# Two of every 64 gathered tiles moved to SyncE and ScalarE, and quads of scatter products summed in one PSUM bank

## The edit

In the 12 looped rounds of each sum pass GpSimd gathers 62 tiles in place of 64. The last two slots are filled by SyncE (slot 62) and ScalarE (slot 63), row by row: each loads 16 row numbers into registers and issues 16 DMAs of one row (512 B), eight times a round. They start when the round before is multiplied. The row numbers are laid out in the set-up, with six more loads and four more VectorE operations on one partition. The last round of each pass is gathered by GpSimd alone, as before.

In all of the last attention pass, and in the last two groups (of 26) of the first, the four products of a quad are accumulated in one PSUM bank: a matmul of zeros clears all 512 columns, each tile's product is added at its offset from the quad's first destination (read into registers of TensorE), and VectorE adds the bank to `acc` in one instruction of 512 columns (and to `den` in another). In the last group of both passes the 0/1 matrices of a quad are built by one instruction in place of four.

```diff
+HW_SLOTS = (SLOTS - 2, SLOTS - 1)
+HW_SIDE = (32, 64)
+HW_BATCH = BATCHES - 1
+HW_STEP = P // BATCHES
+HW_LOAD = 16
+SUMS = (1, 2, 3)
...
+                        for m in range(2):
+                            nc.vector.scalar_tensor_tensor(hw_rel[m][:, :, :], hw_src[m][:, :, :], float(R),
+                                                           hw_t8[m][:, :, :], ALU.mult, ALU.add)
+                            nc.vector.scalar_tensor_tensor(hw_typ[m][:, :, :], hw_src[m][:, :, :], float(KT),
+                                                           hw_t2[m][:, :, :], ALU.mult, ALU.add)
...
+        hw_in = [sem(f"hw_in{m}") for m in range(2)]
+
+        def by_pool(n, k, last):
+
+            return BT - len(HW_SLOTS) if n in SUMS and k == HW_BATCH and not last else BT
+
+        def batches_before(n, k):
+
+            return sum((ROUNDS - 1) * by_pool(m, k, False) + by_pool(m, k, True) for m in range(n))
+
+        def gather_round(pool, n, table, width, used, before, q, last):
+            for k in range(BATCHES):
+                pool.wait_ge(idx_in[k], (n * ROUNDS + 1) * 16 + q * 16)
+                settle(pool)
+                pool.wait_ge(used, before + q * SLOT_QUADS + (k + 1) * (BT // QT))
+                settle(pool)
+                for j in range(k * BT, k * BT + by_pool(n, k, last)):
+                    nc.gpsimd.indirect_dma_start(
+                        out=rows[:, j, 0:width], out_offset=None, in_=table[:, :],
+                        in_offset=bass.IndirectOffsetOnAxis(ap=idx_slot[:, j:j + 1], axis=0),
+                    ).then_inc(rows_in[k], 16)
+
         def gather(pool, n, table, width, used, before):
 
 
-            with pool.Fori(0, ROUNDS) as q:
-                for k in range(BATCHES):
-                    pool.wait_ge(idx_in[k], (n * ROUNDS + 1) * 16 + q * 16)
-                    settle(pool)
-                    pool.wait_ge(used, before + q * SLOT_QUADS + (k + 1) * (BT // QT))
-                    settle(pool)
-                    for j in range(k * BT, (k + 1) * BT):
-                        nc.gpsimd.indirect_dma_start(
-                            out=rows[:, j, 0:width], out_offset=None, in_=table[:, :],
-                            in_offset=bass.IndirectOffsetOnAxis(ap=idx_slot[:, j:j + 1], axis=0),
-                        ).then_inc(rows_in[k], 16)
+            with pool.Fori(0, ROUNDS - 1) as q:
+                gather_round(pool, n, table, width, used, before, q, False)
+            gather_round(pool, n, table, width, used, before, ROUNDS - 1, True)
 
         def rows_there(engine, n, q, k):
 
-            engine.wait_ge(rows_in[k], (n * ROUNDS + 1) * 16 * BT + q * 16 * BT)
+            last = isinstance(q, int) and q == ROUNDS - 1
+            each = by_pool(n, k, False)
+            if last:
+                engine.wait_ge(rows_in[k], batches_before(n + 1, k) * 16)
+            else:
+                engine.wait_ge(rows_in[k], (batches_before(n, k) + each) * 16 + q * (16 * each))
+
+        def hw_rows(engine, kind, m, n, q, table, index_row, k):
+
+            if k == 0:
+                engine.wait_ge(multiplied, n * NQ + SLOT_QUADS + q * SLOT_QUADS)
+            for lo in range(k * HW_STEP, (k + 1) * HW_STEP, HW_LOAD):
+                _, at = nc.values_load_multi_w_load_instructions(
+                    index_row[m][0:1, bass.ds(q, 1), lo:lo + HW_LOAD].rearrange("o q e -> o (q e)"),
+                    engines=(kind,), min_val=0, max_val=table.shape[0] - 1,
+                    skip_runtime_bounds_check_because="a node's number and an edge's type, both bounded by the inputs")
+                for e in range(HW_LOAD):
+                    engine.dma_start(rows[lo + e:lo + e + 1, HW_SLOTS[m], 0:D],
+                                     table[bass.ds(at[e], 1), :]).then_inc(hw_in[m], 16)
+
+        def hw_rows_there(engine, n, q):
+
+            for landed in hw_in:
+                engine.wait_ge(landed, ((n - 1) * (ROUNDS - 1) + 1) * 16 * P + q * (16 * P))
...
+        def quad_base(g):
+
+            _, firsts = nc.values_load_multi_w_load_instructions(
+                quad_row[0:1, bass.ds(g, 1)], engines=(mybir.EngineType.DVE,), min_val=0, max_val=NP - QT * P,
+                skip_runtime_bounds_check_because="quad_row is the minimum of a node's number and NP - 512")
+            return firsts[0]
...
+        def into_quad(out, lhs, rhs, offs):
+
+            zeros = pick[0:1, 1:1 + QT, :].rearrange("o t c -> o (t c)")
+            nc.tensor.matmul(out, zeros[:, 0:out.shape[0]], zeros, start=True, stop=False)
+            for k in range(QT):
+                last = nc.tensor.matmul(out[:, bass.ds(offs[k], P)], lhs(k), rhs(k), start=False, stop=k == QT - 1)
+            return last
...
+                    if j == SLOT_QUADS - 1 and not isinstance(q, int):
+                        hw_rows_there(pe, n, q)
...
+                hw_of = {1: (tab_rel1, hw_rel), 2: (tab_rel2, hw_rel), 3: (tab_typ, hw_typ)}
+
                 def sp_rounds(sp, n, index):
                     with sp.Fori(0, LAST) as q:
                         for k in range(BATCHES):
+                            hw_rows(sp, mybir.EngineType.SP, 0, n, q, *hw_of[n], k)
                             rows_there(sp, n, q, k)
                             feed(sp, index, q + 1, k)
+
+                def act_rounds(act, n):
+                    with act.Fori(0, LAST) as q:
+                        for k in range(BATCHES):
+                            hw_rows(act, mybir.EngineType.Activation, 1, n, q, *hw_of[n], k)
...
+                def quad_wise(q):
+                    return not split or isinstance(q, int)
...
+                    if isinstance(q, int) and (q, b) == (ROUNDS - 1, 1):
+                        dve.wait_ge(multiplied, n * NQ + SLOT_QUADS - 1 + G * NC + j)
+                        nc.vector.tensor_tensor(
+                            s_mat[:, j % 2, :, :], iota[:, :].unsqueeze(1).to_broadcast([P, QT, P]),
+                            dst_rel[:, (G * NC + j) * QT:(G * NC + j + 1) * QT].unsqueeze(2).to_broadcast([P, QT, P]),
+                            ALU.is_equal).then_inc(s_ready, 1)
+                        return
...
+                    if quad_wise(q):
+                        base = quad_base(G * NC + j)
+                        if j == 0:
+                            rescale(first_col(G * NC))
+                        tile = G * GT + j * QT
+                        dve.wait_ge(multiplied, n * NQ + SLOT_QUADS + G * NC + j + 1)
+                        if split:
+                            dve.wait_ge(c["acc_added"], 1 + tile)
+                            at = acc[:, bass.ds(base, QT * P)]
+                            nc.vector.tensor_tensor(at, at, ps[:, j % 2, :], ALU.add).then_inc(c["acc_added"], QT)
+                            at = den[:, bass.ds(base, QT * P)]
+                            dve.wait_ge(added, n * NT + 2 * QT + tile)
+                            nc.vector.tensor_tensor(at, at, ps[0:H, 2 + j % 2, :], ALU.add).then_inc(added, QT)
+                        else:
+                            at = acc[:, bass.ds(base, QT * P)]
+                            dve.wait_ge(added, n * NT + 2 * QT + tile)
+                            nc.vector.tensor_tensor(at, at, ps[:, j % 2, :], ALU.add).then_inc(added, QT)
+                        return
...
+                        offs = quad_offsets(G * NC + j)
+                        pe.wait_ge(added, n * NT + (G * NC + j + 1) * QT)
+                        last = into_quad(ps[:, j % 2, :], lambda k: weighted[:, j % 2, k, :],
+                                         lambda k: s_mat[:, j % 2, k, :], offs)
+                        if split:
+                            last = into_quad(ps[0:H, 2 + j % 2, :], lambda k: e_e[:, b, j * QT + k, :],
+                                             lambda k: s_mat[:, j % 2, k, :], offs)
+                        last.then_inc(multiplied, 1)
+                        return
```

More of the change, by code:

```diff
@@ L89, in build @@
         acc = sb("acc", [P, NP])
-        den = sb("den", [H, NP])
+        low_rows = sb("low_rows", [P, NP])
+        den = low_rows[0:H, :]
+        hw_rel, hw_typ = ([low_rows[p:p + 1, m * ROUNDS * P:(m + 1) * ROUNDS * P].bitcast(i32)
+                           .rearrange("o (q e) -> o q e", e=P) for p in HW_SIDE] for m in range(2))
         rows = sb("rows", [P, SLOTS, W0])
@@ L98, in build @@
         base_row = sb("base_row", [1, NT], i32)
+        quad_row = sb("quad_row", [1, NQ], i32)
+        off_row = sb("off_row", [1, NT], i32)
         block_row = sb("block_row", [1, NT], i32)
@@ L139, in setup @@
                 dst_i = tmp("dst_i", [P, NT], i32)
-                dst_f = tmp("dst_f", [P, NT])
                 rel_i = tmp("rel_i", [P, NT], i32)
                 typ_i = tmp("typ_i", [P, NT], i32)
-                base_f = tmp("base_f", [P, NT])
                 base_i = tmp("base_i", [P, NT], i32)
@@ L150, in setup @@
                 w3t = tmp("w3t", [H * C3, D])
```

(48 more changed lines are left out.)

## The computation

```python
h = relu(layernorm(x)); x = x + gat(h, edges, W, att_src, att_dst, bias)            # 4 heads of 32
h = relu(layernorm(x)); x = x + rgcn(rgcn(h, w1, sl1, b1), w2, sl2, b2)             # 8 relations
h = relu(layernorm(x)); x = x + relu(sum_by_dst(typed(h[src], edge_type_2)) + h @ W_self.T + b_self)
h = relu(layernorm(x)); x = x + (gat(h, edges, 4 heads of 16) @ proj_W + proj_b)
# rgcn layer: xt = einsum('nd,rde->rne', x, W); msg = xt[rel, src]
#             relu(segment_sum(msg, dst) + x @ SW + b)
# gat: logits = leaky_relu(a_src[src] + a_dst[dst]); softmax over the edges of one dst;
#      out = segment_sum(h[src] * alpha, dst)
```

## The kernel as it stood

| What | Value |
|---|---|
| median of 3 runs | 5838.95 us (5836.38 to 5839.02) |
| the profiled execution, its span | 5830.51 us, 5828.7 us |
| busy share PE, DVE, ACT, POOL | 50%, 50%, 14%, 69% |
| first attention pass, 90 to 1180 us: POOL busy, gathers | 836.96 us, 831 |
| sum pass 1, 1398 to 2440 us: POOL busy, gathers | 784.99 us, 832 |
| sum pass 2, 2499 to 3530 us: POOL busy, gathers | 779.31 us, 826 |
| sum pass 3, 3576 to 4614 us: POOL busy, gathers | 784.48 us, 832 |
| last attention pass, 4660 to 5720 us: POOL, DVE, PE busy | 809.06, 669.38, 564.91 us |
| granted TensorE clock in the sum passes, in the last pass | 0.60, 0.57 |

### Profiler output for the unedited kernel

How to read it: one execution, slowest core, us unless ns; L and a number is a source line. 1 busy time by engine, 2 the same in 40 slices (tenths; PEclk the granted TensorE clock), 3 DMA queues, 4 the chain that set the end, 5 groups by cost and what they waited for, 6 DMA issues and landing times. The chain is left out here.

```text
span 5828.7 us, 75056 instructions
## 1 busy us (share of the span) xinstructions
PE 2892.7 (50%) x15242; PEld 2341.8 (40%) x15243; DVE 2937.9 (50%) x10441; ACT 817.8 (14%) x1684; POOL 4020.1 (69%) x4170
## 2 busy tenths in 40 slices
PE   4666666676333333743333335333333545555556
PEld 2444454443333333433333334333333434444445
DVE  4777777764333333433333335333333546666666
ACT  3222222222000000210000002000000322222220
POOL 3777777703777777567777775777777577777771
PEclk7777777788555555865555558555555655555655
DMA  3222222223222222522222222222222211111111
GB/s 92 55 54 54 54 53 54 53 71 140 54 53 54 53 54 53 190 77 53 53 53 53 53 53 82 53 53 53 53 53 53 52 30 30 29 30 29 30 30 33
DMA packets 266669, 332.15 MB, mean 57 GB/s; under 512 B 155082, under 2 KB 184906, under 8 KB 266378
## 3 DMA queue, kind: packets, MB, share of 16 engines
q0 software_dynamic: 133120, 249.04, 18.2%
q1 hardware_dynamic: 133274, 80.63, 4.6%
HBM read 259.44 MB, written 67.79 MB: 56 GB/s over the span
## 5 line engine op out<-in xcount | busy, mean ns | idle before, releaser
L617 POOL DMA_INDIRECT rows<-tab_rel,idx_slot x1664 | 1570.0, 943 | 779.3 <-issue 776.5
L617 POOL DMA_INDIRECT rows<-tab_gat,idx_slot x1664 | 1657.0, 996 | 620.6 <-issue 573.2
L723 PE MATMUL ps<-s_mat,rows 128*128 128x128 f32 x4992 | 1150.3, 422 | 1872.7 <-DMA rows<-tab_rel,idx_slot 1202.4
L723 PEld LDWEIGHTS ps<-s_mat,rows 128*128 128x128 f32 x4992 | 1065.1, 323 | 1961.9 <-issue 1890.6
L737 DVE TENSOR_TENSOR acc<-acc,ps 128x128 f32 x2496 | 720.2, 289 | 1889.7 <-PE ps L723 1605.9
L617 POOL DMA_INDIRECT rows<-tab_typ,idx_slot x832 | 785.0, 944 | 298.5 <-issue 297.9
L1455 PE MATMUL ps<-s_mat,g_weighted 128*128 128x128 f32 x3328 | 708.7, 379 | 243.5 <-DVE s_mat L637 194.4
L1455 PEld LDWEIGHTS ps<-s_mat,g_weighted 128*128 128x128 f32 x3328 | 611.6, 275 | 322.8 <-issue 224.0
L1428 DVE TENSOR_TENSOR acc<-acc,ps 128x128 f32 x1664 | 476.0, 286 | 124.2 <-PE ps L1459 20.7
L1373 ACT ACTIVATE g_dist<-ps,neg_p 128x512 f32<-128x512 f32 x416 | 286.0, 687 | 1467.1 <-PE ps L1318 1434.7
L730 DVE TENSOR_TENSOR s_mat<-ps,dst_rel 128x512 f32<-128x512 f32 x624 | 424.3, 684 | 86.2 <-issue 57.5
(11 more groups left out here) (186 smaller groups left out, 2342.3 us busy)
## 6 DMA issues: line engine op xcount, KB each, us to landing
rows<-tab_gat,idx_slot POOLq DMA_INDIRECT x1664
rows<-tab_rel,idx_slot POOLq DMA_INDIRECT x1664
tab_rel<-p_stage SPq DMA_DIRECT2D x50, 512.0 KB
tab_rel<-s_stage SPq DMA_DIRECT2D x50, 512.0 KB, 3.1
rows<-tab_typ,idx_slot POOLq DMA_INDIRECT x832
tab_typ<-s_stage SPq DMA_DIRECT2D x12, 512.0 KB, 2.9
g_dtm_i<-in_dst_row SPq DMA_DIRECT2D x52, 65.0 KB, 2.2
idx_slot<-idx_src SPq DMA_DIRECT2D x208, 4.0 KB, 1.7
```

The lines of the kernel that those rows point to most:

```text
L617: nc.gpsimd.indirect_dma_start(out=rows[:, j, 0:width], out_offset=None, in_=table[:, :], in_offset=bass.IndirectOffsetOnAxis(ap=idx_slot[ ...
L723: last = nc.tensor.matmul(ps[:, j % 2, k * P:(k + 1) * P], rows[:, j * QT + k, 0:D], s_mat[:, j % 2, k, :], start=True, stop=True)
```

## Measured

The kernel now needs 1.6% less time.

The changed kernel takes 5745.28 us (median of 4 runs, 5740.39 to 5746.20) beside 5837.66 us before: ratio 0.9839, 95% interval 0.9827 to 0.985. That is 92 us less; the forecast was 5741 us. The trace of each kernel is of one execution, which took 5740.39 us here and 5830.51 us before.

The account below looks back on a forecast made before the run. GpSimd's gathers, one every 1.24 us, were taken to pace the sum passes. From 5839 us, 89 went for gathers, 6 and 8 for quad-wise sums, and 5 came back for set-up: 5741 us, range 5715 to 5830.

Parts of the forecast that it names:

- The condition: Sum passes: SyncE and ScalarE each bring 128 rows in less than a round; issue, landing and last product within 77 us.
- The forecast's rival: Sum passes: a dynamic row costs SyncE 0.63 us, a round takes 91 us, time about 6250 us; slower had chance 0.14.
- expected -6 us: Last attention pass, some 12 quads behind the last gather: quad-wise sums save 0.5 us a quad, 6 us.
- a step of the forecast: Last attention pass: GpSimd goes on at 1.24 us a gather to its end, so quad-wise sums pay only behind the last gather.
- expected -8 us: First attention pass, where `den` has adds too: quad-wise sums save another 8 us.
- The step that failed: End of the first attention pass: quad-wise sums, with `den` adds saved too, were taken to shorten the time by 8 us.
- expected +5 us: Set-up: grows by about 5 us, from six issues and four one-partition operations.
- its large term: Sum passes: 2 gathers fewer in each of 12 rounds in 3 passes, 72 x 1.24 = 89 us, all on the path.
- two small ones: Quad-wise sums: 6 us saved in the last attention pass and another 8 in the first.

## Review

### Why the prediction was right, and which of its terms were not

**The main cause.** The kernel became 92 us faster because GpSimd, which sets the pace of the three sum passes with one gather every 1.25 us, issues 72 gathers fewer, and the two engines that took them over keep within its time. 72 x 1.25 = 90 us; the sum passes went from 3214.8 to 3124.7 us, 90.1 us. With this part of the change alone the sum passes took 3124.9 us and the kernel 80 us less (ratio 0.9863, interval 0.9847 to 0.988); with the other part alone it took what it took before (ratio 1.0001, 0.9992 to 1.0011). With the two tiles fetched by nobody it took 5747 us, ratio 0.984: their fetch costs nothing that can be measured.

**The condition was the forecast's weak point, and it held narrowly.** SyncE and ScalarE each had to bring their 128 rows of a round within GpSimd's 77 us. The forecast left 72 us of these for issuing, 0.56 us a row, and took 0.40 to 0.45 us a row with everything, 51 to 58 us. The 72 us were right: most rounds have 72 to 73 us between SyncE's first and last issue, and 5 us go for the landing, the last product and the next load. The cost was undersized. A row takes 0.40 us by itself and each load of sixteen row numbers 1.3 us, so ScalarE needs 59.8 us, 0.47 us a row. SyncE also feeds the indices, which this estimate left out: 16 rows with load and feed take it 8.7 us, and a round about 68 us. So some 5 us of slack were left and not the 14 to 21 of the forecast; with every row issued twice (0.73 us a pair) a round became 35.2 us longer and the kernel took 7055 us. The forecast's rival, a row at the 0.63 us at which a feed of 128 pieces follows the last, didn't come true: the issue of one row takes SyncE 0.225 us, that of a feed 0.49.

**The quad-wise sums in the last attention pass: expected -6 us, measured -15.9 us.** The forecast took 0.5 us off each of the 12 quads behind the last gather. From there on the pass takes 37.6 us and not 44.0, so the size was right, but partly by luck. The 3.54 us that it read for a quad lie where VectorE also has two scans of the group to do; in the steady part before, a quad comes every 2.78 us, and now every 2.54, which is 0.25 us a quad. The rest comes from TensorE's clock: its granted share was 0.50 to the end before and rises here from 0.50 to 1.00 at 5665 us, after a stretch in which TensorE was busy 22.2 of 31.0 us (25.9 of 44.0 before), and the last four quads then come after 1.7 to 2.2 us. They alone give 3.2 of the 6.4 us. In all five traces with quad-wise sums in this pass the clock rises before its end, in both without it doesn't.

The other 9.8 us lie in the stretch in which GpSimd gathers, which fell from 1070.8 to 1061.0 us. Here a step of the forecast failed: it had GpSimd go on at 1.24 us a gather up to the last one, so that nothing could be won before it. Once a group, in the kernel before, a gather takes twice its time while VectorE runs copies and compares from SBUF to SBUF. The timeline of the kernel before:

```profile
5688.34 1.92 POOL L617 DMA_INDIRECT rows<-tab_gat,idx_slot  x1 [0.30 <-issue]
5688.34 0.41 DVE L1405 TENSOR_TENSOR g_weighted<-rows,g_e_e 128x256 f32<-128x256 f32 x1
...
5688.67 0.28 DVE L1410 COPY g_weighted<-g_e_e 128x256 f32<-128x256 f32 x1
5688.88 0.88 DVE L637 TENSOR_SCALAR s_mat<-iota,dst_rel 128x128 f32<-128x128 f32 x4
```

And the same place in a group of the changed kernel, where VectorE comes to it at another moment:

```profile
5604.28 0.41 DVE L1519 TENSOR_TENSOR g_weighted<-rows,g_e_e 128x256 f32<-128x256 f32 x1
5604.61 0.28 DVE L1524 COPY g_weighted<-g_e_e 128x256 f32<-128x256 f32 x1
5604.82 0.89 DVE L702 TENSOR_SCALAR s_mat<-iota,dst_rel 128x128 f32<-128x128 f32 x4
5604.94 1.07 POOL L652 DMA_INDIRECT rows<-tab_gat,idx_slot  x1 [0.30 <-DVE g_weighted L1519]
```

The gather takes 1.07 us there. Summed over the 832 gathers, their time above 0.944 us is 33.1 us before and 23.3 us after, which is the whole difference; with the rows' part of the change alone the stretch stays at 1071.0 us, with quad-wise sums in the last attention pass and not in the first it is 1060.0. The Trainium skill, page "SBUF — State Buffer", section "Who interferes with whom", says that a VectorE copy or tensor_scalar in a two-port mode and GpSimd exclude each other, and names the descriptors that GpSimd writes as what waits. The trace agrees as far as it goes: each of the 24 gathers over 1.2 us in this pass before, and of the 11 after, runs beside a build of the 0/1 matrices (the `TENSOR_SCALAR` rows). But 230 other gathers of the pass before run beside one too and stay below 1.2 us. The 24 long ones there last 1.84 to 1.98 us; a build begins 0.46 to 0.60 us after each, and its first instruction takes 0.27 us. Five more have a build beginning 0.58 to 0.61 us after them: they keep their 0.94 to 0.97 us, and it is the build's first instruction that takes 0.41 us. So one of the two waits, and which one hangs on the moment. The quad-wise sums moved the moments: the 11 long gathers of the changed kernel's last pass last 1.25 to 1.78 us. No run here took those instructions alone away.

**The quad-wise sums at the end of the first attention pass: expected -8 us, measured the other way.** This pass became 11.5 us longer. With its last two groups added tile by tile again it was 7.8 us shorter, and all seven traces fall into two classes, 1149 to 1150 us with the quad-wise sums there and 1138 to 1142 without (some 2 us of the gap are a slightly slower gather in three of the four with them). The step that failed is that a saving of VectorE was counted as a saving of time. VectorE did get shorter, one add of 0.69 and one of 0.67 us for eight of 0.27 to 0.29. But in this pass there are two products a tile, so TensorE gets two clearing matmuls a quad. The granted clock is 0.57 in the first 8 us behind the last gather's landing and 0.69 in the 18 us after them, near the lower of its two levels (1.2 and 2.4 GHz), and 1.00 only from 1224 us on; before, it was 0.68, 0.78 and then 1.00. The timeline of the changed kernel there:

```profile
1198.98 0.58 PE L737 MATMUL ps<-pick 1*128 1x512 bf16 x1 [1.29 <-DVE s_mat L702]
1199.49 2.08 PE L739 MATMUL ps<-s_mat,g_weighted 128*128 128x128 f32 x8
1201.50 0.58 PE L737 MATMUL ps<-pick 1*4 1x512 bf16 x1
1202.01 1.87 PE L739 MATMUL ps<-s_mat,g_e_e 128*4 128x128 f32 x8
...
1204.02 0.69 DVE L1564 TENSOR_TENSOR acc<-acc,ps 128x512 f32 x1 [2.12 <-PE ps L739]
```

A quad is 0.58 + 2.08 + 0.58 + 1.87 = 5.1 us of TensorE, and VectorE waits 2.12 us for it. At the upper level VectorE paced this end before, with a quad every 3.02 us; with the quad-wise sums one comes every 2.9 us there. So the loss lies in the quads at the lower level: from the first to the fifth of the 12 behind the last gather 22.0 us pass and 18.4 before. From the last gather to the move of the denominators it takes 52.1 us and not 47.2, which is 5 of the 11.5 us. In the three other traces with the sums there it takes 48.9 to 49.5 us, in the other two without them 47.8 and 46.4, so only 1 to 3 us of these 5 are found each time.

The other 6.6 us lie in the stretch of the gathers, 1090.8 us before and 1097.4 after, and they are the gathers' own time: the 832 take 838.5 us before and 845.1 us after. It is what shortened the last pass, the other way round: 91 of them last over 1.2 us and 82 did, all beside a build of the 0/1 matrices. In the last round, where the code differs, the growth is 1.8 us (84.6 us beside 82.8), but that round takes 84.3 also in the run that adds tile by tile. The rest is spread over rounds whose VectorE and TensorE work is the same; why more gathers meet a build at the wrong moment there is open.

**The set-up: expected +5 us, measured +4.2 us.**

So the sum of the forecast came out within 4 us of the measured time, partly by luck: its large term was right within 1 us, and two small ones were wrong by -10 and +20 us. What the quad-wise sums are worth in all is about 4 us in the traces (-15.9 + 11.5) and nothing in the timed runs of that part alone. The rows' part alone ran 14 to 15 us slower in three of its four executions than in the one that was profiled. Part of that may be the gather, which takes 944 ns in some executions and 947 in others, some 9 us over all: in the three changed kernels whose profiled execution has 944 ns it is the fastest of its four (by 4 to 14 us), in the two with 947 ns and several executions it is not. No trace of a slower execution shows it, and the rest stays unexplained.

### What to carry to other kernels

Where one engine's issue rate sets the pace of a stage, count what it issues times its start-to-start spacing; work that another engine can issue within the same period comes off the time one for one. Price the replacement by an issue of the same shape in the trace, add the register arithmetic and the loading of the registers, and compare the sum with the period less what must land and be multiplied before the next one starts, since past that the loss is large. Count every other duty of the engine, here SyncE's feeds of indices. A saving on one engine at the end of a stage counts only up to the next engine's time for the same piece, taken at the clock level that the rows show there. And where one engine's instructions stretch another's, as here the builds of the 0/1 matrices some gathers, a change that only shifts their moments can win or lose 10 us of a pass.

### What the runs showed of the hardware

- The time of a DMA issue depends on its shape: 0.225 us on SyncE and 0.213 us on ScalarE for one row of 512 B, 0.33 us for a store of 66 or 512 KB from SBUF to a table in HBM, 0.49 us for a load of 128 pieces of 32 B from SBUF. A row with a dynamic source came every 0.40 us, a second DMA from the same register after 0.32 us.
- A load of 16 registers from SBUF took SyncE 1.3 us.
- An indirect gather of GpSimd took 944 ns in some executions and 947 ns in others, over all of a run (medians; the means of the sum passes' gathers are 943.5 and 945.7). On 4,160 gathers that is about 9 us, as much as the small terms of this case.
- Single gathers took up to 1.98 us, each of those over 1.2 us beside a VectorE `tensor_scalar` from SBUF to SBUF; summed over a pass of 832 this was 53 to 60 us in the first attention pass and 23 to 33 in the last, in the kernel before and the changed one.
- A clearing matmul of 512 bf16 columns took 0.37 us at a granted clock of 1.00 and 0.58 us at 0.50.
